# Turning normalised rows with transposing DMAs in place of TensorE transposes

## The diff under test

`ln3` of phase A leaves TensorE and VectorE: SP issues one transposing DMA per tile, from `yt` to `ry`. In phase C SP issues one per tile from `X2` to `XT`; the TensorE transposes and ScalarE's eviction go. The users wait for the DMA's semaphore, and so does the next writer of the source buffer. The stores of the output go from SP's list to GpSimd's.

```diff
 # TensorE
         def fm_chunk(st, weights, sl, oc, g):
-            w.wait_ge(S["yev"], 4 * g + 4)
+            for i in range(2):
+                w.wait_ge(S[f"yt{i}"], 16 * (2 * g + 2))
...
-            if kind == "ln3":
-                w.wait_ge(S["yn"], a + 1)
-                w.wait_ge(S["yev"], a)
-                for c in range(8):
-                    tp = e.transpose(ph[:, 3 * 1024 + c * 128:3 * 1024 + (c + 1) * 128],
-                                     yt(a)[:, c * 128:(c + 1) * 128], idb[:])
-                tp.then_inc(S["trp"], 1)
...
-                for c in range(8):
-                    tp = e.transpose(ph[:, 3 * 1024 + c * 128:3 * 1024 + (c + 1) * 128],
-                                     X2[tt % 2][:, c * 128:(c + 1) * 128], idb[:])
-                tp.then_inc(S["tr2"], 1)
                 w.wait_ge(S["fo"], tt)
-                w.wait_ge(S["xt"], tt + 1)
+                w.wait_ge(S[f"xt{tt % 2}"], 16 * (tt // 2 + 1))
 # ScalarE
-                    w.wait_ge(S["trp"], a - 1)
+                    w.wait_ge(S[f"yt{a % 2}"], 16 * (a // 2))
...
-                e.copy(XT[tt % 2], ph[:, 3072:4096]).then_inc(S["xt"], 1)
 # VectorE
-                e.tensor_copy(sv(ry, (g % 4) * 4096 + (a % 4) * 128, [512, 8], [1, 128]),
-                              sv(ph, 3 * 1024, [128, 8], [1, 128])).then_inc(S["yev"], 1)
 # GpSimd, at its end
+        for kind, tt in STEPS_C:
+            if kind == "out":
+                w.wait_ge(S["fin"], tt + 1)
+                e.dma_start(out=..., in_=XS[tt % 4]).then_inc(S[f"o{tt % 4}"], 16)
 # SP, phase A
+            elif kind == "ln3":
+                g = a // 4
+                w.wait_ge(S["yn"], a + 1)
+                if g >= 4:
+                    w.wait_ge(S["pj"], CHUNK["v", 4 * (g - 4) + 3, 1] + 1)
+                e.dma_start_transpose(out=sv(ry, (g % 4) * 4096 + (a % 4) * 128, [512, 8], [1, 128]),
+                                      in_=yt(a)).then_inc(S[f"yt{a % 2}"], 16)
 # SP, phase C
-            if kind == "out":
...
+            if kind == "ffn":
+                w.wait_ge(S["x2"], tt + 1)
+                if tt >= 2:
+                    w.wait_ge(S["ffn"], tt - 1)
+                e.dma_start_transpose(out=XT[tt % 2].rearrange("p (a n) -> p a n", a=8),
+                                      in_=X2[tt % 2]).then_inc(S[f"xt{tt % 2}"], 16)
```

More of the change, by code:

```diff
@@ L257, in signal @@
             S[n] = es.enter_context(nc.semaphore("s_" + n))
-    signal("trp", "pj", "qk", "pvl", "op", "tr2", "ffn")
-    signal("sq", "yn", "pjev", "pra", "ex", "sq1", "sq2", "x2", "xt", "sq3", "fo")
-    signal("eps", "cst", "bn", "ag", "rstd", "nmr", "yev", "prv", "lg", "s1", "mx", "sub", "zs", "rz", "pd",
+    signal("pj", "qk", "pvl", "op", "ffn")
+    signal("sq", "yn", "pjev", "pra", "ex", "sq1", "sq2", "x2", "sq3", "fo")
+    signal("eps", "cst", "bn", "ag", "rstd", "nmr", "prv", "lg", "s1", "mx", "sub", "zs", "rz", "pd",
            "bias", "mg", "ga", "bn1", "ag1", "r1", "x1", "bn2", "ag2", "r2", "m2", "bn3", "ag3", "r3", "m3",
@@ L268, in build_program @@
     signal("z0", "un", "gt")
-    signal("cl", "xa0", "xa1", "xa2", "wk0", "wk1", "wk2", "wk3", "wv0", "wv1", "wq0", "wq1", "wq2", "wq3",
+    signal("yt0", "yt1", "xt0", "xt1", "cl", "xa0", "xa1", "xa2", "wk0", "wk1", "wk2", "wk3", "wv0", "wv1", "wq0", "wq1", "wq2", "wq3",
            "zero", "g1", "g2", "wb0", "wb1", "v0", "v1", "s0", "s1r", "wg0", "wg1", "wg2", "wg3", "gl0", "gl1",
@@ L329, in v_chunk @@
             dst = chunk_banks(st)
-            w.wait_ge(S["yev"], tt + 1)
+            w.wait_ge(S[f"yt{tt % 2}"], 16 * (tt // 2 + 1))
             for ic in range(8):
@@ L396, in pe_program @@
             kind, a, b_ = st
-            if kind == "ln3":
-                w.wait_ge(S["yn"], a + 1)
-                w.wait_ge(S["yev"], a)
-                for c in range(8):
-                    tp = e.transpose(ph[:, 3 * 1024 + c * 128:3 * 1024 + (c + 1) * 128],
-                                     yt(a)[:, c * 128:(c + 1) * 128], idb[:])
-                tp.then_inc(S["trp"], 1)
-            elif kind == "k":
+            if kind == "k":
                 w.wait_ge(S[f"wk{b_ // 2}"], 16)
@@ L557, in act_program @@
                 if tt >= 2:
-                    w.wait_ge(S["tr2"], tt - 1)
+                    w.wait_ge(S[f"xt{tt % 2}"], 16 * (tt // 2))
                 e.activation(X2[tt % 2], XS[tt % 4], AF.Identity, bias=sc(31), scale=sc(30)).then_inc(S["x2"], 1)
@@ L827, in pool_program @@
                 gn += 1
+        for kind, tt in STEPS_C:
+            if kind == "out":
+                w.wait_ge(S["fin"], tt + 1)
+                e.dma_start(out=bass.AP(t["out"], tt * 128 * D, [[D, 128], [1, D]]), in_=XS[tt % 4]).then_inc(S[f"o{tt % 4}"], 16)
+        for i in range(4):
+            w.wait_ge(S[f"o{i}"], 16 * (NQ // 4))
     def sp_program(e):
@@ L940, in sp_program @@
         for kind, tt in STEPS_C:
-            if kind == "out":
-                w.wait_ge(S["fin"], tt + 1)
-                e.dma_start(out=bass.AP(t["out"], tt * 128 * D, [[D, 128], [1, D]]), in_=XS[tt % 4]).then_inc(S[f"o{tt % 4}"], 16)
+            if kind == "ffn":
[4 more added lines that the diff above has]
+                                      in_=X2[tt % 2]).then_inc(S[f"xt{tt % 2}"], 16)
             elif kind == "next":
@@ L947, in sp_program @@
                     x_again(tt + 1)
-        for i in range(4):
-            w.wait_ge(S[f"o{i}"], 16 * (NQ // 4))
     with nc.allow_non_contiguous_dma(reason="skewed rows"):
```

## The program it belongs to

```python
OFFSETS = sorted(set(range(33)) | {48, 64, 96, 128, 192, 256, 384, 512, 768, 1024, 1536})
def attn(x, ...):                                   # x: (2, 8192, 1024), 16 heads of 64
    q, k, v = heads(split(x @ qkv_w.T + qkv_b))
    for i, o in enumerate(OFFSETS):
        qk = einsum('bhnd,bhnd->bhn', q, shift(k, o))
        logits[i] = where(pos >= o, qk / 8 * (1 + q @ scale_embed[i]) + pos_bias[i], -1e30)
    p = softmax(logits)
    out = sum(p[i] * shift(v, o)) * if_gain
    return out * sigmoid(x @ gate_w.T + gate_b) @ out_w.T + out_b
x = x + layernorm(attn(layernorm(x)))
x = x + layernorm(ffn(layernorm(x)))                # ffn: x @ W + b, W 1024x1024 unfolded from small factors
```

## The kernel as it stood

| | |
|---|---|
| time, median of 2 runs | 907.29 us (907.1 to 907.48) |
| profiled execution's own time | 912.85 us |
| its span on the slowest core | 911.2 us |
| busy: PE, DVE, ACT, POOL | 634.3, 405.1, 274.9, 180.2 us |
| transposes of phase A, line 401 (PE) | 224 matmuls, 19.5 us busy |
| their evictions, line 653 (DVE) | 28, 19.4 us busy |
| PE waiting at line 401 for ACT's normalised rows, 20 to 235 us | 55.7 us in 7 waits |
| two stores of `rv` in the chain of waits, from 65.65 and from 104.47 us | 13.22 and 14.24 us |

### One profiled run, no edit

How to read it: one execution, slowest core, us unless ns; L and a number is a source line. 1 busy time by engine, 2 the same in 40 slices (tenths; PEclk the granted TensorE clock), 3 DMA queues, 4 the chain that set the end, 5 groups by cost and what they waited for, 6 DMA issues and landing times.

```text
span 911.2 us, 13824 instructions; the slowest of 8 cores (901.1 to 911.2 us)
## 1 busy us (share of the span) xinstructions
PE 634.3 (70%) x4896; PEld 326.7 (36%) x4896; DVE 405.1 (44%) x741; ACT 274.9 (30%) x399; POOL 180.2 (20%) x239
## 2 busy tenths in 40 slices
PE   0196969999994776636653083565978877878873
PEld 0143434444442443313321041333544433434431
DVE  1331323355521141552540335275247777777773
ACT  0243334545531433322331011021112223223232
POOL 8000018888201000000000332455310000000000
PEclk9998979999997789767767585778898999999986
DMA  7999984344225677887768988966491543534211
GB/s 129 202 266 335 324 260 140 103 115 146 73 62 102 191 82 119 100 115 110 79 101 188 164 165 96 134 90 177 120 271 30 170 139 122 174 122 139 93 47 46
DMA packets 197438, 128.49 MB, mean 141 GB/s; under 512 B 164952, under 2 KB 165080, under 8 KB 194812
## 3 DMA queue, kind: packets, MB, share of 16 engines
q1 hardware_dynamic: 184460, 77.37, 38.8%
q0 software_dynamic: 11904, 50.14, 22.8%
q10 hardware_dynamic: 1008, 0.11, 0.1%
HBM read 85.39 MB, written 52.69 MB: 152 GB/s over the span
## 4 chain that ended last, share of the span: by engine, by line
PE 28%; DVE 23%; DMA 18%; SPq 16%; issue 8%; ACT 6%; DVEq 1%; ACTq 0%
PE ps L323 19%; DMA rw<-cimg 7%; SPq L870 6%; DMA vimg<-rv 4%; DVE stt L573 4%; DVE stt L574 3%; DVE rw L682 3%; DMA rx<-xs 3%; SPq L873 3%; SPq L857 2%; PE ps L430 2%; PE ps L333 2%; DVE rq L713 2%; ACT rx L545 2%; SPq L868 2%
## 5 line engine op out<-in xcount | busy, mean ns | idle before, releaser
L323 PE MATMUL ps<-ry,rw 128*128 128x512 f16 x960 | 232.3, 398 | 34.7 <-ACT rx L519 33.8
L323 PEld LDWEIGHTS ps<-ry,rw 128*128 128x128 f16 x960 | 93.6, 102 | 151.4 <-issue 59.1
L333 PE MATMUL ps<-rw,ry 128*128 128x512 f16 x448 | 119.8, 422 | 0.0
L387 PE MATMUL ps<-rk 112*64 112x64 f16 x1024 | 66.2, 297 | 50.6 <-DMA rk<-vimg 37.6
L387 PEld LDWEIGHTS ps<-rk 112*64 112x64 f16 x1024 | 56.9, 129 | 64.5 <-issue 64.5
L430 PE MATMUL ps<-rw 128*128 128x512 f16 x256 | 72.6, 434 | 0.0
L534 ACT ACTIVATE rx<-rx 128x704 f32<-128x704 f32 x16 | 12.6, 790 | 181.9 <-DVE rx L603 181.9
L653 DVE COPY ry<-ps 128x1024 f16<-128x1024 f16 x28 | 19.4, 692 | 104.3 <-PE ps L401 104.3
L333 PEld LDWEIGHTS ps<-rw,ry 128*128 128x128 f16 x448 | 44.3, 105 | 58.9 <-issue 21.4
L430 PE MATMUL ps<-rq,rw 128*128 128x512 f16 x256 | 63.7, 394 | 0.0
L372 PE MATMUL ps<-seb,rq 64*64 64x44 f16 x512 | 18.3, 277 | 62.1 <-ACT rs L483 62.1
(11 more groups left out here) (89 smaller groups left out, 811.3 us busy)
## 6 DMA issues: line engine op xcount, KB each, us to landing
rx<-xs SPq DMA_DIRECT2D x28, 512.0 KB, 10.0
plimg<-rq POOLq DMA_DIRECT2D x8, 1024.0 KB, 67.9
pcimg<-rq POOLq DMA_DIRECT2D x8, 1024.0 KB, 99.4
rq<-xs SPq DMA_DIRECT2D x16, 512.0 KB, 5.4
out<-rq SPq DMA_DIRECT2D x16, 512.0 KB, 3.0
vimg<-rv SPq DMA_DIRECT2D x28, 256.0 KB, 5.0
simg<-rs SPq DMA_DIRECT2D x32, 224.0 KB, 3.0
cimg<-rs SPq DMA_DIRECT2D x16, 448.0 KB, 4.0
```

Source lines behind the costliest of these rows:

```text
L323: mm = e.matmul(dst, weights[:, wof:wof + 128], ry[:, sl * 4096 + ic * 512:sl * 4096 + (ic + 1) * 512], start=(ic == 0), stop=(ic == 7))
L333: mm = e.matmul(dst, ry[:, yo:yo + 128], rw2[:, half * 4096 + ic * 512:half * 4096 + (ic + 1) * 512], start=(ic == 0), stop=(ic == 7))
L387: mm = e.matmul(ps[r * 64:(r + 1) * 64, b * 512 + hp * 128 + half * 64:b * 512 + hp * 128 + half * 64 + 64], sv(rk, p + 1024 + h * 64, [1, ...
```

## On the chip

The kernel now needs 7.6% more time.

The changed kernel takes 976.22 us (975.37 to 977.07, 2 runs) against 907.29 us: a ratio of 1.076, with a 95% interval of 1.0713 to 1.0806, which is 69 us slower. The profiled execution's slowest core has a span of 975.5 us. Some executions come out slower by several per cent, with a lower granted clock on some of their cores; the medians given for the experiments are over all executions of a kernel, the ratios leave the slow ones out.

What follows compares the result with a forecast made beforehand. DMA engines were taken to bound the kernel until about 150 us, TensorE to 250 us, neither in phase C; 907 + 30 in phase A + 0 in phase C + 5 at the end gave about 942 us, range 906 to 1010.

Steps and rivals of the forecast that it cites:

- What bounds the kernel: Phase A: DMA engines limit until about 150 us (share 0.89), TensorE from 150 to 250 us; in phase C neither.
- What TensorE gains: Phase A: only the 12 tiles turned while TensorE is full gain from dropping its transposes, about 7 us.
- 2 or 3 us at each late boundary: Later group boundaries of phase A: each loses 2 or 3 us, which eats the 7 us saved on TensorE.
- Landing in a crowd, 15 us or more: Crowded first stretch: a transposing 256 KB transfer lands in 15 us or more, against 8 us in a quiet one.
- about 10 us exposed at the start: Start of phase A: a tile normalised about 6 us before first use leaves some 10 us of its transfer exposed.
- 10 us more at each of the next three boundaries: Phase A's next three groups: some 10 us exposed at each; with the start about 35 us, part given back.
- 30 us forecast: Phase A as a whole: 30 us added in the sum, from the exposed transfers less what is given back.
- Nothing gained or lost in phase C's steps: Phase C: transposes and copy end before anything VectorE waits for, and a quiet transfer just fits, so 0 us.
- 8 were assumed and 8.4 were free: Phase C: a quiet transfer was estimated at 8 us; the FFN could start late enough to leave 8.4 us free.
- 5 us in the drain at the end: End of phase C: the drain at the end adds some 5 us.

## Afterwards

### Why the prediction was right in its direction and range, and short in its size

The main cause: at the start each transposing DMA is 1056 packets of mostly 256 bytes, on SyncE's queue, which takes turns packet for packet with GpSimd's, whose bulk loads and zero fills come in packets of about 6 KB: the two queues moved 1231 and 1223 packets in the same 35 us. It lands in 21 to 55 us there instead of 3 to 7, and TensorE's first projection matmul moves from 45.1 to 112.0 us. With the bulk held back behind the first four tiles, plain copies of the same pieces landed in about 5 us and the first matmul came at 40.2 us; without that wait they took up to 60 us, and it came at 114.6 us. The second cause, about 10 us, is the output store's move to GpSimd.

- **What bounds the kernel.** The prediction called the first 150 us bound by the DMA engines and the rest of phase A by TensorE. The runs agree: with only the 12 late tiles of phase A moved by copies the kernel took 1.004 times as long (1.0002 to 1.0083), so the loss lies with the tiles turned beside the bulk transfers.
- **What TensorE gains.** Some 7 us were to be saved where TensorE is full, and eaten by 2 or 3 us at each late boundary. With only those tiles moved by copies the three late boundaries cost 6.9 us of waiting, and the kernel's time all but stayed. The cost held; the saving was not measured apart.
- **Landing in a crowd, 15 us or more, so about 10 us exposed at the start.** This is the term that was mis-sized. It was read from a plain store of the same 256 KB, which took 13 to 14 us in the crowd. But the same bytes in rows of 2 KB, as that store has them, are 144 packets (counted where plain copies of such rows stood in: 4032 more for 28 tiles), and a transposing DMA is 1056; with turns taken packet for packet the wait goes by packets, not by bytes. And the sum counted one transfer at the start, where the first group needs four: standing end to end in one queue they moved the start by 66.9 us. With the same bytes copied in 2 KB runs the first matmul came at 68.4 us, and at 114.6 us in pieces of 256 bytes.
- **10 us more at each of the next three boundaries.** This didn't come about. (Four times 10 us are 40, which the prediction gave as about 35 and put into its sum as 30.) While TensorE stood still the bulk transfers finished; in the window from 112 to 150 us the DMA share is 0.54, after 1.02 from 60 to 112. In all six boundaries after the start TensorE waited 18.5 us for the transfers (130.5 us in 7 waits, of which the first is 112.0), 13.3 us of it at the first three. Before, it had waited 15.5 us for normalised rows after its first projection matmul, nearly all of it at 81.0 and 120.8 us. The sum over phase A, 30 us forecast, measured 59.5 us: one delay far too small, and three that hardly went beyond the waits of before.
- **Nothing gained or lost in phase C's steps.** Right: 226.0 us before and 225.7 after. A transfer there lands in 3.1 us, where 8 were assumed and 8.4 were free.
- **5 us in the drain at the end.** The size was 10 us, for another reason. The last tile's transfer lands in 3.0 us, and its FFN starts 3.3 us after the normalised row, where with the transposes and the copy it started 3.8 us after. What grew is the time behind the last store: GpSimd's closing DRAIN of 9.13 us. Before, GpSimd closed 240 us ahead of the end (9.56 us), and SyncE's DRAIN behind its last store took 7 ns. With only the stores moved to GpSimd the kernel took 1.0097 times as long (1.0068 to 1.0125).

By the two parts: copies in phase A alone cost a ratio of 1.068, phase C with the moved store 1.0117, in sum 1.080, against 1.076 measured for the whole.

What stays open: in the two profiles phase B is 8 us shorter after the change than before (357.2 and 365.5 us from the first coarse scores to the first output projection). With copies in phase A alone it was 364.0 us and with phase C alone changed 366.2 us, so neither part shows it. With only the output stores moved, which leaves phase B as it was, it took 357.5 to 362.6 us on the eight cores of another chip. So part or all of the 8 us may be a difference between executions or chips; the cause stays open.

### What to carry to other kernels

Price a transfer beside bulk traffic by its packets on one DMA engine times the time of a turn with the other queue (0.35 us here), not by its bytes or by the median landing of a larger-grained one, and count how many stand in line. A transposing DMA cost nothing in phase C here, where it landed in 3.1 us and its user could wait 8.4; at a start where weights and zero fills still run, it delays everything behind it. Holding the bulk back moves the start forward again, but the bulk then delays the next groups: with copies in pieces of 256 bytes the ratio fell from 1.068 to 1.021 and not to 1. And let an engine whose closing is long finish its list early: the last store of a program belongs to one whose closing is short.

### What the runs showed of the hardware

- Two queues with work are served one packet each: 1231 and 1223 packets in 35 us, 1341 and 1344 in 30 us, with means of 5.6 and 7.0 KB on one queue and 0.8 and 0.9 KB on the other.
- A transposing DMA of 128 x 1024 f16 is 1056 packets; SyncE takes 1.2 us to issue it, 5.96 to 25.02 us for those issued while the bulk ran. On the slowest core it lands in 3.0 us at best, and in 55.4 us at worst.
- GpSimd's closing DRAIN takes 9.13 us behind a store that it has issued and waited for (966.2 us, in the changed kernel), and 9.56 us where its list ends with arithmetic (668.3 us, in the kernel before). It lengthens the program only where GpSimd finishes last: about 9 us with the output stores moved.
